# Layer norms computed inside the last tile of the stage before, and the work between stages moved

## The diff under test

The helpers of the norm are split into groups of tiles. The two cross-attentions and the latent attention take the next norm into their own block: statistics of a tile right after its residual, then the moments, the root and normalising of six tiles before the last tile is done and of two after it. The blocks that only held a norm are gone. The constants and composite weights of the latent attention are computed in the last tile of the masked cross-attention; the routing choice is taken on VectorE in the projections of the latent attention. The norms that stay at the head of the cross-attentions run in two groups of four tiles. The bias of the FFN is one product over the eight rows of b instead of eight products, in the FFN's block. The loads for the unmasked cross-attention are issued in the FFN's block: weights and the first context at its start, the second context behind the loads of the rows.

```diff
+        def plan_norm(*ends):
+            r, g0 = ln_done[0], ln_groups[0]
+            ln_done[0] += 1
+            ln_groups[0] += len(ends)
+            return r, g0, tuple(zip((0,) + ends[:-1], ends))
+        def norm_stats(p):
+            nc.vector.bn_stats(stats[:, ds(p, 1), :].rearrange("p o x -> p (o x)"), xt[:, ds(p, 1), :].rearrange("p o d -> p (o d)"))
+        def norm_moments(dve, plan, g, counted=0):
+            a_, b_ = plan[2][g]
+            for j in range(max(a_, counted), b_):
                 nc.vector.bn_stats(stats[:, j, :], xt[:, j, :])
             dve.drain()
-            for j in range(NT):
+            for j in range(a_, b_):
                 nc.vector.bn_aggr(mv[:, j, :], stats[:, j, :])
             dve.drain()
-            nc.vector.tensor_scalar_add(vare[:], mv[:, :, 1], 1e-5).then_inc(s_stat, 1)
-            if between:
-                between(dve)
-            dve.wait_ge(s_rstd, r + 1)
-            for j in range(NT):
+            nc.vector.tensor_scalar_add(vare[:, a_:b_], mv[:, a_:b_, 1], 1e-5).then_inc(s_stat, 1)
+        def norm_roots(pool, plan, g):
+            a_, b_ = plan[2][g]
+            pool.wait_ge(s_stat, plan[1] + g + 1)
+            nc.gpsimd.tensor_tensor(rstd[:, a_:b_], vare[:, a_:b_], neghalf[:, 0:b_ - a_], ALU.pow).then_inc(s_rstd, 1)
+        def norm_apply(dve, plan, g):
+            dve.wait_ge(s_rstd, plan[1] + g + 1)
+            for j in range(*plan[2][g]):
                 nc.vector.tensor_scalar(xn[:, j, :], xt[:, j, :], mv[:, j, 0:1], rstd[:, j:j + 1],
                                         ALU.subtract, ALU.mult).then_inc(s_xn, 1)
-        def ln_gpsimd(pool, r):
-            pool.wait_ge(s_stat, r + 1)
-            nc.gpsimd.tensor_tensor(rstd[:], vare[:], neghalf[:, 0:NT], ALU.pow).then_inc(s_rstd, 1)
-        def ln_tensor(pe, r):
-            for j in range(NT):
+        def norm_turn(pe, plan, j0, j1):
+            r = plan[0]
...
+                    if prep:
+                        prep.composites(pe)
+                    norm_turn(pe, following, 0, 2)
                     pe_ut(pe, NT - 1, 1)
                     pe_out(pe, NT - 2, 0)
+                    norm_turn(pe, following, 2, 3)
                     pe_v(pe, NT - 1, 1)
+                    norm_turn(pe, following, 3, 4)
                     pe.wait_ge(s_res, p0 + NT - 1)
                     pe_out(pe, NT - 1, 1)
+                    if prep:
+                        prep.values(pe)
+                    norm_turn(pe, following, 4, 6)
+                    if prep:
+                        prep.scores(pe)
+                    norm_turn(pe, following, 6, NT)
...
                     dve.wait_ge(s_omm, p + p0 + 1)
                     nc.vector.tensor_tensor(xt[:, ds(p, 1), :], xt[:, ds(p, 1), :], ps[:, 6:7, D:2 * D], ALU.add).then_inc(s_res, 1)
+                    dve.drain()
+                    norm_stats(p)
...
+                    if prep:
+                        prep.constants(dve)
                     step(NT - 1, 1)
+                    norm_moments(dve, following, 0, 6)
+                    norm_apply(dve, following, 0)
                     vec_norm(dve, NT - 1, 1)
+                    if prep:
+                        prep.spread_values(dve)
                     vec_residual(dve, NT - 2)
                     vec_residual(dve, NT - 1)
+                    norm_moments(dve, following, 1, NT)
+                    if prep:
+                        prep.blocks(dve)
+                    norm_apply(dve, following, 1)
...
+                    act.wait_ge(s_qc, p0 + NT)
+                    norm_copies(act, following, 0, 6)
+                    if prep:
+                        prep.keep_scores(act)
+                    norm_copies(act, following, 6, NT)
...
+                    norm_roots(pool, following, 0)
+                    norm_roots(pool, following, 1)
...
-                     fb=W.put("fb", [1, NTILE, D], a["L0_ffn_b"].rearrange("(o t) d -> o t d", o=1)),
+                     fb=W.plain("fb", "L0_ffn_b"),
...
+                def composites(pe):
+                    pe.wait_ge(s_lw, n_lw)
+                    def tiled(x):
+                        return bc(x, 1, 8)
+                    for h in range(2):
+                        mm = pe.matmul(ps[0:HD0, 5, 0:HD0], wukv[:, h, HD0:2 * HD0], wdkv[:, h, 0:HD0], start=h == 0, stop=h == 1)
+                    mm.then_inc(s_vc, 1)
+                    pe.matmul(ps[:, 4, 0:P], wdq[:], tiled(wuq[:]), start=True, stop=True)
+                    for h in range(2):
+                        pe.matmul(ps[:, 4, P:2 * P], wdkv[:, h, :], tiled(wukv[:, h, 0:HD0]), start=h == 0, stop=h == 1)
+                    pe.matmul(ps[:, 4, 2 * P:3 * P], wkr[:], tiled(wqr[:]), start=True, stop=True)
+                    pe.wait_ge(s_hp, 1)
+                    pe.transpose(ps[:, 4, 3 * P:4 * P], hpad[:].rearrange("p a x -> p (a x)"), ident[:])
+                def values(pe):
+                    pe.wait_ge(s_vcc, 1)
+                    pe.matmul(ps[:, 5, P:2 * P], wvc[:].rearrange("p x d -> p (x d)"), tiled_wo, start=True, stop=True).then_inc(s_mm, 1)
+                def scores(pe):
+                    pe.wait_ge(s_sg, 1)
+                    for t in range(NTILE):
+                        mm = pe.matmul(ps[:, 7, t * S:(t + 1) * S], sgn[:, t:t + 1].broadcast_to([32, P]), pe_t[:], start=True, stop=True)
+                    mm.then_inc(s_rs, 1)
+                def keep_scores(act):
+                    act.wait_ge(s_rs, 1)
+                    nc.scalar.copy(order[:].rearrange("p t s -> p (t s)"), ps[:, 7, :])
+                def constants(dve):
+                    dve.wait_ge(s_lw, n_lw)
+                    nc.vector.tensor_scalar(neg[:], sig[:], 0.0, None, ALU.is_lt)
+                    nc.vector.tensor_scalar(sgn[:], sig[:], 0.0, None, ALU.is_gt)
+                    nc.vector.tensor_scalar(rank[:], c_count[:], -1.0, float(NTILE), ALU.mult, ALU.add)
+                    nc.vector.memset(prep.epscol[:], 1.1920929e-07)
+                    nc.vector.tensor_copy(prep.hsum[:], bc(c_head[:], 1, 4))
+                    nc.vector.tensor_tensor(prep.hmask[:], c_head[:, 0:4], c_head[:, 4:8], ALU.add)
+                    nc.vector.tensor_copy(prep.identb[:], ident[:])
+                    nc.vector.tensor_copy(prep.causalb[:], c_causal[:])
+                    nc.vector.memset(hpad[:], 0.0)
+                    for k in range(8):
+                        nc.vector.memset(octal[:, :, k:k + 1], float(8 ** k))
+                    for i, x in enumerate((w["qn"], w["kn"])):
+                        nc.vector.tensor_tensor(wpick[:, i, :, :], ident[:].rearrange("p (x d) -> p x d", d=16), bc(x[:], 1, 8), ALU.mult)
+                    dve.drain()
+                    nc.vector.tensor_copy(hpad[:, :, 0:8], bc(c_head[:], 1, 4)).then_inc(s_hp, 1)
+                    nc.vector.tensor_reduce(prep.nwcol[:], wpick[:].rearrange("p i x d -> p i (x d)"), AX, ALU.add)
+                    nc.vector.tensor_tensor(ranks[:], ident[0:NTILE, 0:NTILE], rank[0:NTILE, :], ALU.mult)
+                    dve.drain()
+                    nc.vector.tensor_reduce(prep.myrank[:], ranks[:], AX, ALU.add)
+                    nc.vector.tensor_tensor(sgn[:], sgn[:], neg[:], ALU.subtract).then_inc(s_sg, 1)
+                def spread_values(dve):
+                    dve.wait_ge(s_vc, 1)
+                    nc.vector.tensor_copy(wvc[:], bc(ps[0:HD0, 5, 0:HD0], 1, 8)).then_inc(s_vcc, 1)
+                def blocks(dve):
+                    dve.wait_ge(s_mm, 1)
+                    nc.vector.tensor_tensor(prep.bd[:], ps[:, 4, 0:3 * P].rearrange("p (i e) -> p i e", i=3), bc(c_bd[:], 1, 3), ALU.mult)
+                    nc.vector.tensor_copy(prep.hsel[:], ps[:, 4, 3 * P:4 * P])
+                    nc.vector.tensor_tensor(prep.bdv[:], ps[:, 5, P:2 * P], c_bd[:], ALU.mult)
+                def choose(dve):
+                    nc.vector.tensor_reduce(top[:], order[:].rearrange("p t s -> p s t"), AX, ALU.max)
+                    dve.drain()
+                    nc.vector.tensor_tensor(order[:], order[:], bc(top[:], 1, NTILE), ALU.is_equal)
+                    dve.drain()
+                    nc.vector.tensor_tensor(order[:], order[:], bc(rank[:], 2, S), ALU.mult)
+                    dve.drain()
+                    nc.vector.tensor_reduce(top[:], order[:].rearrange("p t s -> p s t"), AX, ALU.max)
+                    dve.drain()
+                    for b in range(2):
+                        nc.vector.tensor_scalar(prep.sel[:, b, :], top[0:NTILE, :], prep.myrank[:, 0:1], None, ALU.is_equal)
+                    nc.vector.tensor_scalar(digit[:].rearrange("o m k -> o (m k)"), top[0:1, :], -1.0, float(NTILE), ALU.mult, ALU.add)
+                    dve.drain()
+                    nc.vector.tensor_tensor(digit[:], digit[:], octal[:], ALU.mult)
+                    dve.drain()
+                    nc.vector.tensor_reduce(octal[:, :, 0], digit[:], AX, ALU.add)
+                    dve.drain()
```

(145 more changed lines are left out.)

95 lines of the change are left out of this document (3 added, 92 removed).

## The computation

```python
def _layernorm(x, axis=-1, eps=1e-05):
    m = jnp.mean(x, axis=axis, keepdims=True)
    v = jnp.var(x, axis=axis, keepdims=True)
    return (x - m) / jnp.sqrt(v + eps)

x = x + _L0_xattn_ref(_layernorm(x), ctx_1024, ctx_1024, mask, ...)   # masked cross-attention, 1601 keys
x = x + _L0_attn_ref(_layernorm(x), ...)                              # 16 heads of 16, causal over 64 tokens
x = x + _L0_ffn_ref(_layernorm(x), tile_sigs, W, b)                   # routed by position, below
x = x + _L1_xattn_ref(_layernorm(x), ctx_1024, ctx_1024, ...)         # unmasked cross-attention
x = x + _L1_attn_ref(_layernorm(x), ...)                              # state space mixer
x = x + _L1_ffn_ref(_layernorm(x), ...)                               # 64 experts

def _L0_ffn_ref(x, tile_sigs, W, b):      # W: 8 x 256 x 256, b: 8 x 256
    scores = jnp.einsum('sp,tp->st', pe, jnp.sign(tile_sigs))
    idx = jnp.argmax(scores, axis=-1)                     # one of 8 per position
    y_all = jnp.einsum('bsd,tod->bsto', x, W) + b
    idx4 = jnp.broadcast_to(idx[None, :, None, None], (B, S, 1, D))
    return jnp.take_along_axis(y_all, idx4, axis=2)[:, :, 0]
```

## Where the time went without the edit

| what | value |
|---|---|
| time, median of 3 | 1,008.73 us |
| profiled execution: its own time / span | 1,006.7 us / 1,004.9 us |
| TensorE / VectorE / ScalarE / GpSimd busy | 75% / 45% / 27% / 26% |
| mean granted TensorE clock | 0.869 of full speed |
| TensorE busy, 50 to 150 us (masked cross-attention) | 99.0 of 100 us |
| TensorE busy, 375 to 400 us (unmasked cross-attention) | 24.8 of 25 us |
| VectorE idle before the reciprocal at 162.39 us (waits for the last value product) | 6.24 us |
| VectorE idle before the reciprocal at 194.90 us (waits for the first root) | 10.88 us |
| 16 products of the routing scores, after the masked cross-attention | 3.51 us |
| end of the last copy into xnT ahead of the latent attention | 181.95 us |
| a norm of eight tiles: statistics / aggregation / root / normalising / transposes | 2.71 / 0.64 / 1.65 / 2.67 / 3.67 us |
| DMA engines busy, 275 to 300 us | all of the time, 407 GB/s |
| first and second store of the FFN's rows issued | 300.22 and 311.63 us |

### Its profile

One profiled execution on the slowest core, in us unless ns is written; L12 is line 12 of the kernel. 1 busy time (PEld: TensorE's weight loads), 2 busy tenths in 40 slices (PEclk: granted clock), 3 DMA queues, 4 the chain that ended last, 5 costly groups with the idle time before them and its releaser, 6 DMA issues. The chain is left out here.

```text
span 1004.9 us, 19451 instructions
## 1 busy us (share of the span) xinstructions
PE 757.7 (75%) x6609; PEld 487.8 (49%) x6609; DVE 455.3 (45%) x1258; ACT 269.4 (27%) x531; POOL 266.0 (26%) x299
## 2 busy tenths in 40 slices
PE   4899997768752899798699786876457677776746
PEld 2455655335532455456544475764235455543315
DVE  3222224466564222222356376768865343432216
ACT  2121221454252121121126433113302222221140
POOL 0200000101140300000003144313037777776420
PEclk9999999777777899899699855599769999998789
DMA  9989980200295069996119443001047888889867
GB/s 347 384 321 414 403 354 1 83 2 1 79 411 157 11 246 363 412 395 274 32 33 211 104 94 78 4 1 42 1 144 238 251 253 259 258 252 276 260 213 314
DMA packets 70763, 200.36 MB, mean 199 GB/s; under 512 B 11905, under 2 KB 37729, under 8 KB 64929
## 3 DMA queue, kind: packets, MB, share of 16 engines
q1 hardware_dynamic: 60706, 176.29, 51.1%
q0 software_dynamic: 7680, 20.98, 6.5%
q10 hardware_dynamic: 2304, 2.10, 0.7%
HBM read 185.51 MB, written 13.83 MB: 198 GB/s over the span
## 5 line engine op out<-in xcount | busy, mean ns | idle before, releaser
L1863 PE MATMUL ps<-moe_wgu,moe_xgT 128*128 128x256 f32 (+1 forms) x320 | 92.5, 415 | 27.1 <-DMA moe_wgu_second<-moe_gate_up 18.9
L1981 POOL DMA_INDIRECT moe_xg<-xn_rows,moe_idx x80 | 78.4, 981 | 79.7 <-DVE moe_idx L1932 48.9
L1990 POOL DMA_INDIRECT y_rows<-moe_ysb,moe_row x80 | 79.3, 991 | 33.4 <-issue 18.0
L1863 PEld LDWEIGHTS ps<-moe_wgu,moe_xgT 128*128 128x128 f32 (+1 forms) x320 | 54.6, 191 | 40.9 <-issue 19.5
L1851 PE MATMUL ps<-ident,moe_xg 128*128 128x128 f32 x160 | 36.2, 310 | 48.7 <-DMA moe_xg<-xn_rows,moe_idx 48.5
L1336 POOL TENSOR_TENSOR ss_dec<-ss_dec,ss_cT 128x256 f32<-128x256 f32 x48 | 39.8, 862 | 101.7 <-ACT ss_dec L1291 53.3
L1965 ACT ACTIVATE moe_hs<-ps 128x128 f32<-128x128 f32 x80 | 22.2, 277 | 162.8 <-PE ps L1863 162.7
L1942 DVE TENSOR_TENSOR moe_hrow<-moe_hs,ps 128x128 f32<-128x128 f32 x80 | 22.9, 287 | 83.6 <-ACT moe_hs L1965 83.4
L1181 PE MATMUL ps<-ss_dec 64*64 64x32 f32 (+2 forms) x1792 | 46.3, 255 | 16.1 <-issue 14.6
L1149 PE MATMUL ps<-xnT,w_win 128*128 128x512 f32 x128 | 58.1, 611 | 0.0
L1937 DVE COPY moe_xgT<-ps 128x256 f32<-128x256 f32 x80 | 33.9, 424 | 50.8 <-PE ps L1851 50.3
(11 more groups left out here) (366 smaller groups left out, 1453.2 us busy)
## 6 DMA issues: line engine op xcount, KB each, us to landing
x0ctxT<-ctx_T SPq DMA_DIRECT2D x8, 3202.0 KB, 18.7
x1ctxT<-ctx_T SPq DMA_DIRECT2D x8, 3202.0 KB, 17.9
x0ctxN<-ctx SPq DMA_DIRECT2D x8, 3072.0 KB
x1ctxN<-ctx SPq DMA_DIRECT2D x8, 3072.0 KB
moe_wgu<-moe_gate_up SPq DMA_DIRECT2D x80, 256.0 KB, 3.5
moe_wdn<-L_ffn_We_down SPq DMA_DIRECT2D x80, 128.0 KB, 3.3
moe_yg<-y_rows SPq DMA_DIRECT2D x7, 1024.0 KB, 10.9
ss_dec<-seg_rows SPq DMA_DIRECT2D x8, 768.0 KB, 16.4
```

Of the source, the lines that this page charges most:

```text
L1863: mm = pe.matmul(ps[c * n_:(c + 1) * n_, 2 + a2, 0:2 * FE], xgT[:, a2, h, c * n_:(c + 1) * n_], src[:, a4, h, :, :].rearrange("p x f -> p ...
L1981: nc.gpsimd.indirect_dma_start(out=xg[:, a4, :], out_offset=None, in_=xn_rows, in_offset=bass.IndirectOffsetOnAxis(ap=idx[:, a4:a4 + 1], a ...
L1990: nc.gpsimd.indirect_dma_start(out=y_rows, out_offset=bass.IndirectOffsetOnAxis(ap=row[:, a4:a4 + 1], axis=0), in_=ysb[:, a4, :], in_offse ...
```

## Measured

Faster: a run takes 2.8% less time than it did.

The changed kernel takes 978.2 us (median of ten runs, 974.07 to 983.68), beside 1,008.21 us for the kernel before over its runs on the same chips. The medians differ by 30.0 us. The ratio of the means of the same runs is 0.9718, with a 95% interval of 0.9683 to 0.9752: 28 us less, with an interval of 25 to 32. The forecast was 982 us, 973 to 991.

A forecast was written before the change was run, and what follows sets the result against it. A serial chain, with nothing saturated, was taken to bound the stage tails; savings 7 + 12 + 1 + 5.5 + 1.5 = 27 us, less 1 for statistics, from 1,008.7 us. Predicted 982 us, range 973 to 991.

The forecast's parts named there:

- First boundary: Masked cross-attention's last residual to latent projections: gap from 16.7 us to near 9.5, so 7 us less.
- The mis-sized term: Gap expected to stay between the masked cross-attention's last residual and the latent projections: near 9.5 us.
- Second boundary: Latent attention's last addition to first placed FFN weight: 18.3 us, held by the issuing queue, to about 6.5; 12 less.
- A store that no longer queues behind the context: In the FFN, the first row store no longer queues behind context loads: 1 us less.
- The statistics per tile: One more statistic on VectorE per tile (0.34 us plus a drain), mostly in idle time: 1 us more in sum.
- Its strongest way to a slower kernel: All 24 statistics on the chain (0.65 each, 16 us) and second context half 16 us late: 1,014 us; slower 0.01.
- The other half of that way: Second context half, issued only at the FFN's end, lands 16 us after the unmasked attention's second tile wants it.
- Fourth and third boundary: Unmasked cross-attention to mixer: 10.7 us to about 5, 5.5 less; FFN's end: only the root (1.65) overlaps statistics, 1.5 less.

## Review

### Why the prediction was right, and where its terms were off

**The main cause.** The change takes the serial work between stages off the path: 30.7 us at four stage boundaries, read as the distance between the same events in the two traces. The first, from the masked cross-attention to the latent attention, lost 11.3 us; the second, to the FFN, 11.5; the third, to the unmasked cross-attention, 1.4; the fourth, to the mixer, 6.5. Everything else in the span changed by 1.5 us in sum, and the whole time fell by 28 us.

Parts of the change were undone one at a time, on another chip, where the changed kernel's ratio to the kernel before, 0.9718, would make 976.6 us. With all of the next norm behind the last residual of both cross-attentions again, and no block added, the first boundary grew by 5.8 us, the fourth by 6.2, and the kernel took 988.34 us. With the routing choice in front of the barrier, the first boundary grew by 4.5 us (984.74 us). With the norm in front of the FFN back in its own block, the second grew by 5.05 us (982.51 us), and with the context loads back in that block as well by another 4.8 us (986.34 us). These pieces make 26.4 of the 30.7 us. The growth of a boundary is each time that of one trace. The whole times of the kernels with the choice and with the norm block alone are not clear of their scatter.

The forecast put the boundaries at 26 us less (7, 12, 1.5 and 5.5). They gave 4.7 us more than that, nearly all of it (4.3) at the first. The span fell by 29.2 us only, since mixer and experts took 2.3 us more in the changed kernel's trace; to that extent it is luck that the total of 26 came so near.

**First boundary: the mechanism was right, the size was not.** The forecast said that six tiles would be normalised while VectorE waits for the last value product, and that 7 us would go; 11.3 went. The mis-sized term is what stays between the last residual and the projections. It was put near 9.5 us, without a sum that adds it up; it measured 4.0, and 5.35 with the 1.35 us by which TensorE's tail in front of the residual grew, for which the forecast had about 2. It named 3.5 us of routing score products in the old gap and did not say what becomes of them. Those 16 products take 1.99 us now, at a granted clock of 1.00 (2.4 GHz), where they took 3.51 us at 0.50 (1.2 GHz) after TensorE had stood idle for 3.78 us in the old boundary; and they run while VectorE and GpSimd take the last statistics and root. The routing choice does fit, as forecast, into VectorE's wait in the projections: it ends at 178.38 us, and the first reciprocal starts at 184.03. Put in front of the barrier it costs 4.5 us, inside the projections nothing that the trace shows.

**Second boundary: right, for the reason given.** 12 us were forecast and 11.5 measured. The forecast said that the issuing queue holds the barrier, and that stands: with the loads in the norm's block, the next block started behind the queue's last issue, which ended 4.6 us after the last copy. The norm itself is 5.05 us, the queue 4.8. The remaining 1.65 us are the queue's too: its issues took 16.3 us in the kernel before and 14.6 with norm and loads put back. The bias product, eight pairs of products in the old block, held up the last copy: that ended 12.2 us after the last addition, and 10.4 us after it with norm and loads put back and the product left out. But in the kernel before the queue ended 4.4 us after that copy (279.08 to 283.50 us) anyway, so the product gave nothing by itself. The copy in the kernel before:

```profile
276.00 3.08 ACT L98 COPY xnT<-ps 128x256 f32<-128x256 f32 x8 [12.23 <-PE ps L93]
```

**A store that no longer queues behind the context: wrong.** The forecast gave 1 us for an FFN whose first row store no longer stands behind context loads. The store still meets the context load, because that load moved along with the FFN. In the changed kernel's table of stretches, the four us in which the store is issued (columns: stretch, length, busy time of TensorE, its weight loads, VectorE, ScalarE and GpSimd with counts, granted clock, DMA share, GB/s):

```profile
278.00:282.00 4.00, 0.48 (x12) 0.06 (x4) 2.85 (x6) 1.11 (x2) 1.56 (x2) 0.92 1.08 404
```

From the store's first issue to the first row load it releases are 9.4 us (278.0 to 287.4), before 9.5 (300.2 to 309.7). The FFN became 0.2 us shorter, not 1. All packets of data that moved in these four us, 131 with 1.61 MB, are from SyncE's queue, which has the context load; ScalarE's queue, which has the store, moved its first ones after 282.2, when four stores had been issued since 277.98. These four stores landed 6.7 us after their issue in the median. The FFN's last four, issued when the context had landed, took 2.6. The Trainium skill, page "DMA: Bandwidth & Descriptors", section "Queues, rings and completion order", says that each DMA engine takes turns between the queues that have work, a packet at a time. The trace shows this in part only: from 283 to 284 us both queues move packets, SyncE's for 60% of the engines' time and ScalarE's for 25%, but in the four us before 282 the store had no turn. What it waited for is open. That the two have queues of their own did not keep the store clear of the load.

**The statistics per tile: no cost that the traces show.** The forecast charged 1 us for one more statistic on VectorE per tile. Its strongest way to a slower kernel put all 24 on the chain, at 0.65 us each. In the masked attention's loop VectorE has five more instructions of 0.43 us in 100 us, and TensorE is as busy as before (98.99 of 100 us). Near the end of the masked attention, from the end of a residual to the aggregation behind its statistic are 0.59 us (156.13 to 156.72), so the price of 0.65 was near; what did not happen is that the statistics lie on the chain. The view by line and the table of stretches, changed kernel:

```profile
L75 DVE BATCH_NORM_STATS2 stats<-xt (+1 forms) x5 | 2.1, 428 | 0.8 <-issue 0.8
```

```profile
50.00:150.00 100.00, 98.99 (x716) 58.38 (x714) 31.08 (x79) 23.56 (x44) 2.00 (x5) 1.00 0.95 373
```

The other half of that way, the second context load landing 16 us too late, didn't happen either: it was issued at 294.08 to 295.12 us, SyncE's queue moved its last packets by 316 us, and the second tile's scores, which need it, start at 337.81. The loop of the unmasked attention took 136.3 us, before 137.2.

**Fourth and third boundary.** Forecast 5.5 and 1.5 us less, measured 6.5 and 1.4. At the fourth about 5 us were to stay between the last residual and the mixer, and 4.2 stayed. The transposes of the early tiles fit wholly into TensorE's waits: the last residual ends 4.2 us after the last reciprocal in both kernels (485.01 less 480.82, 459.98 less 455.79).

**What stays open.** The boundaries give 30.7 us and the profiled spans differ by 29.2; mixer and experts took 2.3 us more in the changed kernel's trace. Five traces of the changed code and its variants have 509.2 to 511.7 us there, the kernel before 509.15, so one trace doesn't tell a small cost of the change from scatter. Of the third boundary (1.4 us), where the norm at the head of the cross-attention runs in two groups of four tiles, nothing was undone alone. The same holds for the moved score products and composites at the first. Nor was it tested why the latent attention was 2.1 us shorter (80.7 us, beside 82.8) with the norms back behind the last residuals; the granted clock in its first 8 us was 0.76 there and 0.63 in the changed kernel.

### What to carry to other kernels

Between two stages of a well filled kernel, read the distance from the last write of the data to the first instruction of the next stage, and ask of each piece in it whether it needs the last tile; what needs only the earlier tiles belongs into the wait for the last one. A barrier waits for the issuing queue too (4.6 us here, with the loads in the norm's block): large loads that nobody needs yet should be issued in a block whose compute is longer than the issuing. Work that only a later stage needs (here the routing choice, 5.0 us from its first to its last instruction) can cost nearly its full time in front of a barrier, 4.5 us here, and nothing behind it, in an engine's wait.

### What the runs showed of the hardware that was not expected

**Issuing a load can take as long as a small stage.** The rows of the second context are loaded by two instructions, of 3.07 MB and 0.13 MB. Behind three loads of about 3 MB each, issued within 3 us, these two took 5.99 and 5.09 us to issue in the kernel before, and 3.34 and 5.08 us in the kernel that has norm and loads back in a block in front of the FFN. In the changed kernel, where the first context has landed by then, the same two took 0.51 and 0.45 us.

**A boundary can cost time behind itself.** After the idle time of the third boundary, between FFN and unmasked attention, the first eight query products (512 columns each) ran in 3.67 us in the changed kernel and in 5.51 us in the kernel whose norm in front of the FFN is back in a block of its own, with identical code here. The timeline of the changed kernel, and then of that kernel:

```profile
309.41 3.67 PE L204 MATMUL ps<-xnT,w_x_wq 128*128 128x512 f32 x8 [0.55 <-ACT xnT L106]
```

```profile
311.72 5.51 PE L223 MATMUL ps<-xnT,w_x_wq 128*128 128x512 f32 x8 [0.55 <-ACT xnT L106]
```

The granted clock of both stretches, from the tables of stretches of the changed kernel and of that kernel:

```profile
309.30:319.50 10.20, 9.06 (x33) 4.83 (x34) 1.54 (x3) 1.37 (x2) 1.15 (x3) 1.00 0.38 156
```

```profile
311.50:323.60 12.10, 10.89 (x32) 5.55 (x32) 1.54 (x3) 1.45 (x3) 1.10 (x3) 0.84 0.28 113
```

In both TensorE had been idle for 17 us but for 16 transposes, and the granted clock there was near 0.50 (0.53 and 0.50, so 1.2 GHz nearly throughout). In one the clock was back at 2.4 GHz when the products began, in the other it came back after several of them. That is the 1.8 us by which this boundary is longer (23.77 us) than in the kernel that has the context loads in that block too (21.93); with the routing choice in front of the first barrier (23.87) the same products took 5.61 us. The Trainium skill, page "TensorE: Matmul & The Clock Gate", section "Part 1: The HAM clock gate", says that the slow clock is the resting state, that activity releases it, and that how many products run slow varies from run to run. These two traces agree as far as they go: the clock was low after near idleness and came back at different products. They are of two kernels, so variation between runs of one kernel is not shown.

**GpSimd's root is cheaper for fewer columns.** It took 0.69 us for two columns (0.92 at the second boundary), 1.33 for six and 1.65 for eight, so a small last group shortens the chain by another 0.7 to 1 us.
